# Where an attention and FFN kernel transposes its quantised activations: TensorE and PSUM, or the DMA crossbar

**Profiler page.** One profiled execution on the slowest core, in us unless ns is written; L12 is line 12 of the kernel. 1 busy time (PEld: TensorE's weight loads), 2 busy tenths in 40 slices (PEclk: granted clock), 3 DMA queues, 4 the chain that ended last, 5 costly groups with the idle time before them and its releaser, 6 DMA issues. The chain is left out here.

```text
span 370.9 us, 10423 instructions
## 1 busy us (share of the span) xinstructions
PE 310.3 (84%) x3784; PEld 204.2 (55%) x3784; DVE 289.2 (78%) x696; ACT 279.4 (75%) x423; POOL 164.7 (44%) x281
## 2 busy tenths in 40 slices
PE   0278869899998999999999999999999987932753
PEld 0166357357845684568556865677467735711331
DVE  1997988887888788878888797879587958794671
ACT  2428586699879987998899888998899685731473
POOL 3811706865275616571559055913671270225000
PEclk9999999999999999999999999999999999975895
DMA  7963214100232021402150215011401220000000
GB/s 242 310 207 83 75 43 132 59 4 17 72 104 92 7 63 59 153 0 63 51 170 0 54 46 184 0 46 53 130 4 41 60 71 4 30 14 16 1 30 28
DMA packets 23337, 26.12 MB, mean 70 GB/s; under 512 B 3984, under 2 KB 18960, under 8 KB 23056
## 3 DMA queue, kind: packets, MB, share of 16 engines
q1 hardware_dynamic: 23312, 25.79, 22.7%
HBM read 17.39 MB, written 4.19 MB: 58 GB/s over the span
## 5 line engine op out<-in xcount | busy, mean ns | idle before, releaser
L626 PE MATMUL gv_ps<-w_gv,z8T 128*128 128x512 bf16 x256 | 62.5, 389 | 6.1 <-ACT z8T L812 4.4
L1087 DVE TENSOR_TENSOR wraw<-gv_ps,sg 128x512 f32<-128x512 f32 x64 | 41.4, 686 | 27.5 <-ACT sg L835 26.5
L556 PE MATMUL bank<-q_bd,kT 128*64 128x512 f32 x256 | 57.4, 597 | 1.3 <-DMA q_bd<-qT 1.3
L805 ACT ACTIVATE probs<-bank 128x512 f32<-128x512 f32 x64 | 38.3, 598 | 14.4 <-PE bank L556 14.1
L840 ACT ACTIVATE h<-wraw,hq 128x1024 int16<-128x1024 f32 x32 | 36.7, 1148 | 15.2 <-DVE hq L1096 15.2
L835 ACT ACTIVATE sg<-gv_ps,cg 128x512 f32<-128x512 f32 x64 | 40.4, 680 | 2.8 <-PE gv_ps L626 2.8
L626 PEld LDWEIGHTS gv_ps<-w_gv,z8T 128*128 128x128 bf16 x256 | 23.3, 100 | 33.9 <-issue 5.5
L1089 DVE TENSOR_REDUCE hmax<-wraw 128x1 f32<-128x1024 f32 x32 | 39.0, 1220 | 1.1
L353 POOL TENSOR_TENSOR hd<-hm,cgo 128x1 f32<-128x1 f32 x32 | 6.1, 192 | 72.2 <-DVE hm L1094 72.2
L641 PE MATMUL ffn_ps<-w_out,h8T 128*128 128x256 bf16 x256 | 34.9, 282 | 3.7 <-ACT h8T L845 3.7
L556 PEld LDWEIGHTS bank<-q_bd,kT 128*64 128x64 f32 x256 | 17.4, 136 | 33.8 <-issue 26.7
(11 more groups left out here) (128 smaller groups left out, 693.0 us busy)
## 6 DMA issues: line engine op xcount, KB each, us to landing
x_t<-x SPq DMA_DIRECT2D x8, 512.0 KB, 3.5
ctx_t<-ctxT SPq DMA_DIRECT2D x16, 256.0 KB, 4.0
xb<-x SPq DMA_DIRECT2D x8, 512.0 KB, 5.1
q_bd<-qT SPq DMA_DIRECT2D x128, 32.0 KB, 1.9
y_out<-wraw SPq DMA_DIRECT2D x32, 128.0 KB, 1.7
wraw<-wgvT SPq DMA_DIRECT2D x2, 1024.0 KB, 8.8
wraw<-woutT SPq DMA_DIRECT2D x1, 1024.0 KB, 12.4
w_q<-wqT SPq DMA_DIRECT2D x1, 256.0 KB, 3.3
```

Of the source, the lines that this page charges most:

```text
L556: mm = nc.tensor.matmul(bank[SCORE_BANK[u % 3]][e * SEQ:(e + 1) * SEQ, :], kT[:, c, s * SEQ:(s + 1) * SEQ], q_bd[:, c, :, s * SEQ:(s + 1) ...
L626: mm = nc.tensor.matmul(gv_ps[:, half, part, :], z8T[:, i, t * P:(t + 1) * P], w_gv8[:, i, at:at + GROUP], start=i == 0, stop=i == KC - 1)
L805: nc.scalar.activation(probs[:, c * HPC:(c + 1) * HPC, t, :], bank[SCORE_BANK[u % 3]][:, :].rearrange("p (h s) -> p h s", s=SEQ), ACT.Exp, ...
L1087: nc.vector.tensor_tensor(h_t[:, b, half, :], gv_ps[:, half, 0, :], sg[:, half, :], ALU.mult).then_inc(h_ready, 1)
```

**Timings so far.**

| | before |
|---|---|
| median of 3 runs | 375.62 us (374.18 to 375.81) |
| the profiled execution | 372.69 us |
| its span in the profile | 370.9 us |
| TensorE (PE) busy | 310.3 us, 84% |
| VectorE (DVE) busy | 289.2 us, 78% |
| ScalarE (ACT) busy | 279.4 us, 75% |
| GpSimd (POOL) busy | 164.7 us, 44% |
| `h_evac`, 32 copies on ACT | 32.8 us busy |
| transposes of h8, 256 on PE | 20.1 us busy |

**Reference program.**

```python
x = x + xattn(layernorm(x), ctx)            # projections, softmax, output projection, layernorm
residual = layernorm(x)
h  = rmsnorm(residual) * norm_w
gv = act_quant(h) @ weight_quant(w_gv).T    # 256 -> 2048
value, gate = split(gv)
h  = value * silu(gate)                     # 1024 hidden features
x  = x + residual + act_quant(h) @ weight_quant(w_out).T   # 1024 -> 256

def act_quant(a):                           # one scale for each token
    scale = 127 / clip(max(abs(a)), 1e-5)
    return clip(round(a * scale), -127, 127) / scale
```

**Modification.** The integers no longer go through PSUM. SyncE issues crossbar DMA transposes from SBUF to SBUF: one for the z8 of a group (`turn_z`, at the head of the step's queue) and one for the h8 of each tile (`turn_h`, set among the spreads of q and the stores). They leave int16, and DVE turns that into bf16 (`z_copy`, `h_copy`). h8T has two buffers now, the small scales have one column for each tile, and h8 and the landing tile of h share the space of a weight that was loaded at the start. `z_turn`, `h_turn`, `z_evac` and `h_evac` are gone.

```diff
@@ sync @@
+            def turn_z(k):
+                sp.wait_ge(z8_ready, nth(k, TILES, TILES - 1))
+                sp.sem_inc(stood_sp, 1)
+                sp.wait_ge(z8T_copied, nth(k - 1, 1, 0))
+                sp.sem_inc(stood_sp, 1)
+                sp.dma_start_transpose(z8Ti[:, :, :], z8[:, :, :].rearrange("p t d -> p (t d)")).then_inc(z8T_landed, 16)
+
+            def turn_h(k, t):
+                sp.wait_ge(h8_ready, nth(k, TILES, t))
+                sp.sem_inc(stood_sp, 1)
+                sp.wait_ge(h8T_copied, nth(k, TILES, t - 2) if t >= 2 else nth(k - 1, TILES, 2 + t))
+                sp.sem_inc(stood_sp, 1)
+                sp.dma_start_transpose(h8Ti[:, t % 2, :, :], h8[:, t % 2, :]).then_inc(h8T_landed[t % 2], 16)
+
             def step(k, attend, feed, ahead, far):
+                if feed:
+                    turn_z(k)
                 if far:
                     sp.wait_ge(xh_ready, nth(k + 1, TILES, TILES - 1))
                     load_x(k + 2)
...
-                for t in range(TILES):
-                    if ahead and t < KC:
-                        spread_q(k + 1, t)
-                    if feed:
-                        store(k, t)
+                if feed:
+                    turn_h(k, 0)
+                    turn_h(k, 1)
+                    store(k, 0)
+                    turn_h(k, 2)
+                if ahead:
+                    spread_q(k + 1, 0)
+                if feed:
+                    store(k, 1)
+                    turn_h(k, 3)
+                if ahead:
+                    spread_q(k + 1, 1)
+                if feed:
+                    store(k, 2)
+                    store(k, 3)
@@ tensor @@
-            def z_turn(k):
...
-            def h_turn(k, t):
...
             def down(k, t):
                 pe.wait_ge(h8T_copied, nth(k, TILES, t))
+                pe.wait_ge(y_ready, nth(k, TILES, t - 1) if t else nth(k - 1, TILES, TILES - 1))
                 for i in range(HC):
-                    mm = nc.tensor.matmul(ffn_ps[:, 0:D], h8T[:, i, :], w_out8[:, i, :], start=i == 0, stop=i == HC - 1)
+                    mm = nc.tensor.matmul(ffn_ps[:, 0:D], h8T[:, t % 2, i, :], w_out8[:, i, :], start=i == 0, stop=i == HC - 1)
@@ scalar @@
-            def z_evac(k):
-                act.wait_ge(z8T_ready, nth(k, 1, 0))
-                act.wait_ge(gv_ready, nth(k - 1, 16, 15))
-                nc.scalar.activation(z8T[:, :, :].rearrange("p c n -> p (c n)"), ffn_int, ACT.Copy).then_inc(z8T_copied, 1)
...
-            def h_evac(k, t):
-                act.wait_ge(h8T_ready, nth(k, TILES, t))
-                nc.scalar.activation(h8T[:, :, :].rearrange("p c n -> p (c n)"), ffn_int, ACT.Copy).then_inc(h8T_copied, 1)
@@ vector @@
+            def z_copy(k):
+                dve.wait_ge(z8T_landed, 16 * k)
+                if not (isinstance(k, int) and k == 1):
+                    dve.wait_ge(gv_ready, nth(k - 1, 16, 15))
+                nc.vector.tensor_copy(z8T[:, :, :], z8Ti[:, :, :]).then_inc(z8T_copied, 1)
+
+            def h_copy(k, t):
+                dve.wait_ge(h8T_landed[t % 2], 32 * (k - 1) + 16 * (t // 2 + 1))
+                dve.wait_ge(y_ps_ready, nth(k, TILES, t - 2) if t >= 2 else nth(k - 1, TILES, 2 + t))
+                nc.vector.tensor_copy(h8T[:, t % 2, :, :], h8Ti[:, t % 2, :, :]).then_inc(h8T_copied, 1)
...
             def step(k, attend, feed, ahead, far):
...
                     clip(k, range(3))
+                if feed:
+                    z_copy(k)
                 if far:
                     ahead_stats(k + 2)
...
                     hidden(k, 1)
+                    h_copy(k, 0)
                 if attend:
                     normalise(k, 3)
                 if feed:
+                    hidden(k, 2)
+                    h_copy(k, 1)
                     feed_out(k, 0)
-                    hidden(k, 2)
-                if feed:
+                    hidden(k, 3)
+                    h_copy(k, 2)
                     feed_out(k, 1)
-                    hidden(k, 3)
                 if attend:
                     attend_out(k)
                     attend_stats(k)
                 if feed:
+                    h_copy(k, 3)
                     feed_out(k, 2)
```

More of the change, by code:

```diff
@@ L153, in build_program @@
         z8 = sb("z8", [P, TILES, D], I16)
-        z8T = sb("z8T", [P, KC, GROUP], BF16)
+        z8Ti = sb("z8Ti", [P, TILES * KC, P], I16)
+        z8T = sb("z8T", [P, TILES * KC, P], BF16)
         sg = sb("sg", [P, 2, GROUP])
@@ L157, in build_program @@
         hmax = sb("hmax", [P, 2])
[L158 to L162, removed]
+        hm = sb("hm", [P, TILES])
+        hq = sb("hq", [P, TILES])
+        hd = sb("hd", [P, TILES])
+        h8 = wraw[:, 1, 0:HIDDEN].bitcast(I16).rearrange("p (b n) -> p b n", b=2)
+        h8Ti = wraw[:, 1, HIDDEN:2 * HIDDEN].bitcast(I16).rearrange("p (b i n) -> p b i n", b=2, i=HC)
+        h8T = sb("h8T", [P, 2, HC, P], BF16)
         y_t = wraw2[:, TILES:2 * TILES, :]
@@ L171, in build_program @@
         q_early = [[gv_ps[:, i, c, :] for c in range(KC)] for i in (1, 0)]
-        ffn16 = ffn_ps[:, :].bitcast(BF16)
-        ffn_int = ffn_ps[:, :].bitcast(I16)
         loaded_proj, loaded_rest = sem("loaded_proj"), sem("loaded_rest")
@@ L200, in build_program @@
             sem(n) for n in ("z_ready", "zmax_ready", "zscale_done", "cg_ready", "floor_done"))
-        z8_ready, z8T_ready, z8T_copied = (sem(n) for n in ("z8_ready", "z8T_ready", "z8T_copied"))
+        z8_ready, z8T_landed, z8T_copied = (sem(n) for n in ("z8_ready", "z8T_landed", "z8T_copied"))
         res_ready, gv_ready, silu_ready, h_ready = (sem(n) for n in ("res_ready", "gv_ready", "silu_ready", "h_ready"))
         hmax_ready, hscale_done, h8_ready = (sem(n) for n in ("hmax_ready", "hscale_done", "h8_ready"))
-        h8T_ready, h8T_copied, y_ps_ready, y_ready = (sem(n) for n in ("h8T_ready", "h8T_copied", "y_ps_ready", "y_ready"))
+        h8T_landed = [sem(f"h8T_landed{b}") for b in range(2)]
+        h8T_copied, y_ps_ready, y_ready = (sem(n) for n in ("h8T_copied", "y_ps_ready", "y_ready"))
         hd_ready, norm1_ready, res_scale_ready, bounds_ready, means_ready, table_ready = (
@@ L207, in build_program @@
         stored = sem("stored")
-        stood_dve, stood_pool = sem("stood_dve"), sem("stood_pool")
+        stood_dve, stood_pool, stood_sp = sem("stood_dve"), sem("stood_pool"), sem("stood_sp")
         x_v = x.rearrange("(g t p) d -> g p t d", t=TILES, p=P)
@@ L349, in down_scale @@
             def down_scale(k, t):
-                c = slice(t % 2, t % 2 + 1)
+                c = slice(t, t + 1)
                 pool.wait_ge(hscale_done, nth(k, 2 * TILES, 2 * t))
@@ L468, in _ @@
         def _(pe):
-            for done, n in ((z8T_ready, 1), (gv_ready, 16), (h8T_ready, TILES), (y_ps_ready, TILES)):
+            for done, n in ((gv_ready, 16), (y_ps_ready, TILES)):
                 pe.sem_inc(done, n)
@@ L618, in gate_value @@
                     if t == 0 and half == 0:
+                        if isinstance(k, int) and k == 1 or not isinstance(k, int):
+                            pe.wait_ge(wtern_ready, 3)
                         pe.wait_ge(z8T_copied, nth(k, 1, 0))
@@ L625, in gate_value @@
                         for i in range(KC):
-                            mm = nc.tensor.matmul(gv_ps[:, half, part, :], z8T[:, i, t * P:(t + 1) * P],
+                            mm = nc.tensor.matmul(gv_ps[:, half, part, :], z8T[:, t * KC + i, :],
                                                   w_gv8[:, i, at:at + GROUP], start=i == 0, stop=i == KC - 1)
                         mm.then_inc(gv_ready, 1)
-            def h_turn(k, t):
[L631 to L636, removed]
             def down(k, t):
                 pe.wait_ge(h8T_copied, nth(k, TILES, t))
+                pe.wait_ge(y_ready, nth(k, TILES, t - 1) if t else nth(k - 1, TILES, TILES - 1))
                 for i in range(HC):
-                    mm = nc.tensor.matmul(ffn_ps[:, 0:D], h8T[:, i, :], w_out8[:, i, :], start=i == 0, stop=i == HC - 1)
+                    mm = nc.tensor.matmul(ffn_ps[:, 0:D], h8T[:, t % 2, i, :], w_out8[:, i, :], start=i == 0, stop=i == HC - 1)
                 mm.then_inc(y_ps_ready, 1)
@@ L647, in step @@
                         scores(k, u)
-                if feed:
-                    z_turn(k)
                 if ahead:
@@ L664, in step @@
                 if feed:
-                    h_turn(k, 0)
                     gate_value(k, 2)
@@ L672, in step @@
                 if feed:
-                    h_turn(k, 1)
                     gate_value(k, 3)
@@ L679, in step @@
                     o_project(k, 0)
-                if feed:
-                    h_turn(k, 2)
                 if attend:
@@ L688, in step @@
                     k_project(k + 1, 1)
-                if feed:
-                    h_turn(k, 3)
                 if ahead:
@@ L735, in _ @@
             act.sem_inc(h8_ready, TILES)
-            act.sem_inc(z8T_copied, 1)
```

(30 more changed lines are left out.)

**After the run.** The edit cost 12.7% of the run time.

| | before | after |
|---|---|---|
| median of 3 runs | 375.62 us | 421.38 us (421.29 to 422.65) |
| ratio to before | | 1.1266, 95% interval 1.1208 to 1.1325 |
| span in the profile | 370.9 us | 419.3 us |
| PE, ACT, DVE busy | 310.3, 279.4, 289.2 us | 303.8, 243.9, 307.1 us |

What follows compares the result with a forecast made beforehand. The prediction took TensorE to bound the steady steps, with DMA waits lengthening them from 38.5 to about 44 us. It summed 375.6 + 33 (six steps) + 6 (tail) - 3 (early stages) to about 412 us, range 378 to 450 us.

Steps and rivals of the forecast that it cites:

- TensorE bounds the steady steps: Steady steps: TensorE busy 37.89 of 39.00 us; removing transposes saves 25 us over eight steps if nothing else waited.
- DVE's five copies fit into its free time: DVE in each step: it gains five copies, at most 3.5 us a step, which it has free.
- The transpose: 5 us to land, 1.5 us of SyncE's queue: Each 256 KB DMA transpose: estimated 5 us, and 1.5 us or more of SyncE's queue, replacing a path of about 2 us.
- Its rival in the prediction: Transposes cost SyncE some 0.5 us, land in under 3 us; half of PE's 25 us gained, 363 us; chance of faster 0.12.
- The front of the step: At z's product: gate_value moves by some 3 us, and loads queued behind turn_z move too, with ACT and DVE waiting.
- The spreads of q delay the scores: Spreads queue behind transposes of tiles 2 and 3; second ends near 225 us; 5.5 us times six steps, 33 us.
- A tail of 6 us in the last group: End of the kernel: the last group's serial tail adds some 6 us.
- The early stages give back 3 us: Start of the kernel: the early stages give 3 us or so back.

**Why the prediction was right on the time and wrong on the path.**

The main cause of the 45.8 us: each DMA transpose lands 3.1 us after its issue, in a program whose engines and whose DMA queue work in a fixed order, and the waits for it, and for the x load queued behind it, stand on DVE's path, which sets the length of a step in the changed kernel. With the five copies in place but no transposes the kernel took 374.85 us, 1.0021 of the time before. With the transposes in place and DVE's copy of tile 3 moved behind work that does not need it, the loss shrank from 12.7% to 6.5%. The rest lies, by the traces, at the front of the step, where z8 lands, and in the last group. With all transposes issued at their places but nobody waiting for their data, the kernel still took 393.03 us, 1.0503 of the time before: the x load came late behind the transpose of z8, and DVE waited 3.15 us for it in the step read.

- *The time, 412 us in 378 to 450, slower at 0.84.* Measured 421.38 us. A step was forecast at 44 us and measured 44.5; there are seven intervals from z to z, not six, and they add 44.9 us in all. That the step came out so near is luck: the delay was forecast at the scores and arose at two other places, as the points below show.
- *TensorE bounds the steady steps, so 3 us less work on it are 25 us to gain if nothing else waited.* The first half agrees with the trace: PE was busy for 37.89 of 39.00 us, and z8 lay ready for 0.95 us before PE came to it. The second half, that the relief is there to be gained, failed. With the transposes left out altogether and the copies kept, PE's busy time fell by 20.8 us and ACT's by 36.4, and a step took 38.93 us against 38.50: the chain through DVE (hidden products, quantisation, attention residual, next z) was about 1 us behind, and the copies lengthened it. The one place where the relief shows is the last group, 3 us.
- *DVE's five copies fit into its free time, at most 3.5 us a step.* Right on their size: 0.43 to 0.51 us each on average, 2.5 us a step. Wrong that this is free: without transposes the part of the step in which four of them stand was 1.17 us longer than before, and only a front that had become 0.76 us shorter kept the step at 0.43 us more. And the forecast asked only for their busy time. It did not ask where DVE would stand for the data of the h8 copies, and that cost 3.01 us a step.
- *The transpose: 5 us to land, 1.5 us of SyncE's queue.* Measured 3.1 and 1.25 us, both lower. Its rival in the prediction needed under 3 us and 0.5 us for the kernel to gain. 3.1 us was close to the first, and the kernel was 12.7% slower: the figures of the transpose alone do not decide this, as moving one copy, with the same transposes, gave back half of the loss.
- *The front of the step: the product moves by some 3 us, and the loads behind the transpose move too.* Right on the mechanism, with the delay of the product too high: z8 was ready for it 5.00 us after z's quantisation began, against 3.85 before, so 1.15 us later and not 3. The product itself then ran at a granted clock of 0.60, and its end came 2.3 us later (8.13 against 5.88 us after z). From z to the first hidden product on DVE it took 2.3 us more as well, with waits of 1.44 us for z8 and 1.51 us for x. The two waits are not additive: with the x load put first the time did not change (ratio 1.1323), and PE, idle for 4.90 us, then ran the product at half clock in 3.18 us.
- *The spreads of q delay the scores, 5.5 us a step.* Wrong on the path, right on the queue. (Its own figures, landed near 225 us against scores at 218.6, give 6.4 us.) The second spread left the queue at 243.3 us, just as the scores began, and in the whole execution the scores waited 6.7 us for it, in seven times, against 3.0 us before. The same queue bit at another place: the first spread held back the transpose of tile 3 by 2.2 us, and DVE, in order, stood 3.01 us before its copy with the next step's work behind it. Moving that copy alone gave back 23 us. Two errors hid this from the sum: the delay of the scores was put too high, and the wait of DVE at the copy was left out.
- *A tail of 6 us in the last group.* Too high: from the last z to the end it was 35.22 us against 32.97, 2.3 more. Without the transposes that stretch took 29.95 us, so they cost 5 us there, and PE's and ACT's relief paid back 3.
- *The early stages give back 3 us.* They did not: the first z8 was quantised at 71.69 us against 70.39, 1.3 us later.

The Trainium skill, DMA: Bandwidth & Descriptors, section Rules for kernel authors, advises to issue a DMA early and to "wait on its semaphore late". By that rule, the runs agree: the same DMA waited for 3.7 us of DVE work later made the kernel about 6% of its former time faster than with the wait where it was.

**What to carry to other kernels.**

A busy share of 97% does not say what a saving on that engine is worth. Take its work out, in a run or by following the chain from one step's start to the next, and see how close the next chain is; here it was about 1 us behind, and the change made it longer.

When work moves from an engine to a DMA, look for the first instruction in each queue that will wait for it, and at what stands behind that instruction. If the work behind doesn't need the data, the wait belongs after it. And look at the issuing queue the same way: a DMA that waits for late data holds up loads and transposes that are ready.

**What the runs showed of the hardware.**

- A crossbar transpose of 256 KB from SBUF to SBUF took 1.23 to 1.27 us of SyncE's queue in most cases and landed 3.1 us after its issue in the median (those of h8 3.0 to 4.4 us); a plain load of 256 KB from HBM took 4.0 us to land, and one issue of a spread 0.59 us of the queue. The Trainium skill, Advanced Engine Details and Errata, section X-Bar Transpose (TRN2), says that such transposes are as fast as regular DMAs. For the time to landing this case agrees as far as it goes, 3.1 beside 4.0 us; no run has a plain SBUF to SBUF DMA of 256 KB.
- The 40 transposes added 42,238 packets and 10.5 MB, so some 250 bytes a packet. The share of the hardware queue rose from 22.7% of 370.9 us to 34.1% of 419.3 us, 58.8 us over 40 transposes, 1.5 us of all 16 engines each; that is about 178 GB/s while they ran, worked out from these shares. The same section of the Trainium skill expects 350 to 400 GB/s; by these rows it is about half of that here, among other traffic.
- DVE's cast of 128x1024 from int16 to bf16 took 0.43 us in most cases, but 0.86 us for tile 0 in the step of the changed kernel that is shown, and 1.51 us for tile 0 in the kernel without transposes. Both began while GpSimd worked at a TENSOR_TENSOR with two inputs of 128x512 (221.34 to 223.83 and 199.37 to 201.86 us), and both ended 0.28 us after it (224.11 and 202.14 us); beside GpSimd's TENSOR_SCALAR a cast took 0.42 us (at 189.92 us). That the one holds up the other is read from these times and was not tested.
- TensorE, left idle for 4.6 to 4.9 us by the landing of z8, ran the next product at a granted clock of 0.60 and 0.51, and took 2.66 and 3.18 us for it in place of 1.67 us. With 1.38 us of idleness ahead of the same product, in the kernel whose copy of tile 3 comes later, the clock was 1.00 and it took 1.67 us. Over the whole execution the mean granted clock was 0.966 before, 0.912 after and 0.959 without transposes.
